# Bias transfers of the last layer issued by GpSimd instead of SyncE, and the order of work changed around four joints

### What is the reference?

```python
def L0(x, w):                       # base projection and low-rank experts
    out = jnp.einsum('btc,oc->bto', x, W_base) + b_base
    h = jnp.einsum('btc,erc->bter', x, As)
    return out + jnp.einsum('bter,eor,be->bto', h, Bs, w) * 2.0

def mlp(x, g, u, d):
    return jnp.einsum('bsi,ih->bsh', gelu(x @ g) * (x @ u), d)

def L1(x, router_logits):           # top 2 of 8 experts per batch, and a shared one
    w, sel = jax.lax.top_k(jax.nn.softmax(router_logits, axis=-1), 2)
    w = w / w.sum(axis=-1, keepdims=True)
    dense_w = jnp.zeros((B, E)).at[jnp.arange(B)[:, None], sel].add(w)
    out = sum(dense_w[:, e, None, None] * mlp(x, skill_gate[e], skill_up[e], skill_down[e]) for e in range(E))
    return out + mlp(x, shared_gate, shared_up, shared_down)

def L2(x, y):                       # one mixed weight matrix ("plane") per batch
    w_bot = jnp.einsum('bg,got->bot', y, weight * mask[None])
    return jnp.einsum('bnt,bot->bno', x, w_bot) + bias

def L3(x, onehot):                  # one of 8 experts per batch, with its biases
    e = jnp.argmax(onehot, axis=-1)
    up = jnp.einsum('bsd,bhd->bsh', x, W_up[e]) + b_up[e][:, None, :]
    gate = jnp.einsum('bsd,bhd->bsh', x, W_gate[e]) + b_gate[e][:, None, :]
    return jnp.einsum('bsh,bdh->bsd', silu(up) * gate, W_down[e]) + b_down[e][:, None, :]

x = x + L0(x, cond); x = x + L1(x, cond); x = x + L2(x, cond); x = x + L3(x, cond)
```

### Which lines change?

The 32 bias transfers of the last layer leave SyncE's program; GpSimd issues four of them behind each of its gathers 1 to 8. The late weights are laid out so that those of part 2 lie over gate and the first half of up, and wait for these copies alone; part 3 waits for the down copies. The columns of the plane mixing move from one constant array to another. Four orders change: in VectorE's table work, shared products 3 and 4 are done earlier; the addition of the loose slots goes to the end of its step; the late up matmul of the shared expert goes behind two projections; the last group of the last layer works in halves, and is turned ahead of the previous group's down.

```diff
@@ SyncE
             sp.wait_ge(tab3_ready, 1)
-            for part in range(4):
-                load_biases(part, experts3(part))
             write_planes(0)
             read_planes(0)
             write_planes(1)
+            e = experts3(0)
             read_planes(1)
             sp.wait_ge(mix_done, 2 * GB)
-            load_weights(0, experts3(0))
+            load_weights(0, e)
...
             for u in range(2):
                 sp.wait_ge(wg_ready[u], N1 // 2)
                 sp.wait_ge(wu_ready[u], N1 // 2)
+            load_weights(2, e)
+            e = experts3(3)
+            for u in range(2):
                 sp.wait_ge(wd_ready[u], N1 // 2)
-            load_weights(2, e)
-            load_weights(3, experts3(3))
+            load_weights(3, e)
@@ where the weights lie
-            home, at = (arena, (b + B // 4) % (B // 2)) if b < B // 2 else (late_w3, b - B // 2)
+            if b < B // 2:
+                home, at = arena, (b + B // 4) % (B // 2)
+            else:
+                home, at = late_w3, b % (B // 4) * 2 + (b >= 3 * B // 4)
@@ GpSimd
+            chosen = registers(pool, "chosen", GB)
+
+            def load_biases(q):
+
+                e = load(pool, chosen, tab_3[0:1, q * GB:(q + 1) * GB], EXPERT)
+                for j in range(GB):
+                    nc.gpsimd.dma_start(b3[j * S:(j + 1) * S, q, :], l3b_d[ds(e[j], 1)].rearrange("o p n -> p (o n)")
+                                        ).then_inc(in_b3, 16)
+
             pool.load(regs, slots(1))
             for i in range(1, LAST1):
                 gather(i, values(pool, regs, TOKEN))
                 pool.load(regs, slots(i + 1))
+                load_biases(i - 1)
             gather(LAST1, values(pool, regs, TOKEN))
+            load_biases(NG - 1)
@@ VectorE, the tables
+            shared_mult(3)
             link(V.tensor_reduce(mt[:], eq[:], AX, ALU.add))
             V.tensor_tensor(mb[:], mt[:], k("blk"), ALU.mult).then_inc(mb_ready, 1)
             link(V.tensor_tensor(wpick[:], eq[:], wd[:].unsqueeze(1).broadcast_to([B, SA, E]), ALU.mult))
-            shared_mult(3)
+            shared_mult(4)
             V.tensor_reduce(wrow[:], wpick[:], AX, ALU.add).then_inc(wrow_ready, 1)
...
-            shared_mult(4)
             dve.wait_ge(off_done, 1)
@@ VectorE, the loose slots
                 mult(1, i)
-                if i == LOOSE + 4:
-                    add_loose(values(dve, loose, TOKEN[0:GB]))
...
                 if i == LOOSE + 2:
                     dve.load(loose, tab_off[0:1, S1:SA])
+                if i == LOOSE + 4:
+                    add_loose(values(dve, loose, TOKEN[0:GB]))
@@ VectorE, after the tiles
             keep_x3(0)
+            keep_x3(1)
 
             dve.wait_ge(sh_gelu, LATE + 1)
             dve.wait_ge(sh_u, LATE + 1)
             V.tensor_tensor(hb[0][:], pu[0][:], gl[0][:], ALU.mult).then_inc(sh_h, 1)
-            keep_x3(1)
             keep_x3(2)
@@ VectorE, the last group (q == NG - 1; silu and the copy on ScalarE are halved likewise)
+                    V.tensor_tensor(ug[q % 2][:, 0:I3], pg[q % 2][:, 0:I3], b3[:, q, 0:I3], ALU.add).then_inc(ug_ready, 1)
+                    V.tensor_tensor(ug[q % 2][:, I3:], pg[q % 2][:, I3:], b3[:, q, I3:2 * I3], ALU.add
+                                    ).then_inc(last_gate, 1)
@@ TensorE, after the tiles
             mm(pg[0][:], shw[:, c * P:(c + 1) * P], x1[:, HT:T], start=True, stop=True).then_inc(sh_g, 1)
-            mm(pu[0][:], shw[:, I1 + c * P:I1 + (c + 1) * P], x1[:, HT:T], start=True, stop=True).then_inc(sh_u, 1)
...
             project2(0)
             project2(1)
+
+            mm(pu[0][:], shw[:, I1 + c * P:I1 + (c + 1) * P], x1[:, HT:T], start=True, stop=True).then_inc(sh_u, 1)
             turn(0)
             turn(1)
@@ TensorE, the end
+            turn_hidden(NG - 1)
             down3(NG - 2)
-            turn_hidden(NG - 1)
             down3(NG - 1)
```

More of the change, by code:

```diff
@@ L58 @@
                      ("blk", SA), ("spare", SA), ("tile", N1 + GB), ("neg_e", E)])
-SM, NSM = columns([("cond_er", B), ("cond_mix", GB * B), ("b_base", 1)])
+SM, NSM = columns([("cond_er", B), ("b_base", 1)])
 def constants():
@@ L111, in build @@
         exw = sb("expert_sb", [P, E, W1])
-        wide = sb("wide_sb", [P, 2 * P + 512 + 2 * GB])
+        wide = sb("wide_sb", [P, 3 * P + 512 + 2 * GB])
         eye, b_mix = wide[:, 0:P], wide[:, P:2 * P]
-        diag, diag_at = wide[:, 2 * P:2 * P + 512], wide[:, 2 * P + 512:]
+        cond_mix = wide[:, 2 * P:3 * P]
+        diag, diag_at = wide[:, 3 * P:3 * P + 512], wide[:, 3 * P + 512:]
         arena = sb("arena", [P, B // 2 * W3])
@@ L249, in build @@
         out_sent = sem("out_sent")
+        last_gate, last_silu, last_h3 = sem("last_gate"), sem("last_silu"), sem("last_h3")
+        last_ht_done, last_ht_ready = sem("last_ht_done"), sem("last_ht_ready")
         LAST1 = N1 // 2 - 1
@@ L302, in experts3 @@
                 return load(sp, regs, tab_3[0:1, part * (B // 4):(part + 1) * (B // 4)], EXPERT[0:1] * (B // 4))
[L304 to L308, removed]
             def load_weights(part, e):
@@ L487, in silu @@
                 past(act, h3_ready, max(q - 1, 0))
-                nc.scalar.activation(sl[q % 2], ug[q % 2][:, 0:I3], ACT.Silu).then_inc(silu_ready, 1)
+                if q == NG - 1:
+                    nc.scalar.activation(sl[q % 2][:, 0:P], ug[q % 2][:, 0:P], ACT.Silu).then_inc(silu_ready, 1)
+                    nc.scalar.activation(sl[q % 2][:, P:], ug[q % 2][:, P:I3], ACT.Silu).then_inc(last_silu, 1)
+                else:
+                    nc.scalar.activation(sl[q % 2], ug[q % 2][:, 0:I3], ACT.Silu).then_inc(silu_ready, 1)
             def turn_hidden(q):
@@ L492, in turn_hidden @@
                 past(act, y3_done, max(q - 1, 0))
-                nc.scalar.copy(ht[q % 2], pu[q % 2][:, 0:I3]).then_inc(ht_ready, 1)
+                if q == NG - 1:
+                    nc.scalar.copy(ht[q % 2][:, 0:P], pu[q % 2][:, 0:P]).then_inc(ht_ready, 1)
+                    act.wait_ge(last_ht_done, 1)
+                    nc.scalar.copy(ht[q % 2][:, P:], pu[1 - q % 2][:, P:I3]).then_inc(last_ht_ready, 1)
+                else:
+                    nc.scalar.copy(ht[q % 2], pu[q % 2][:, 0:I3]).then_inc(ht_ready, 1)
             turn(0)
@@ L647, in add_loose @@
                 for u in range(2):
-                    dve.wait_ge(y_added[u], (LOOSE + 4) * GB)
+                    dve.wait_ge(y_added[u], (LOOSE + 5) * GB)
                 for j in range(GB):
@@ L690, in add_blocks @@
                 past(dve, y_added[1 - u], (i + u) * GB)
-                if i * 2 + u == 2 * (LOOSE + 4):
+                if i * 2 + u == 2 * (LOOSE + 5):
                     dve.wait_ge(loose_added, GB)
@@ L750, in add_bias3 @@
                 past(dve, h3_ready, max(q - 1, 0))
-                V.tensor_tensor(ug[q % 2], pg[q % 2][:], b3[:, q, 0:2 * I3], ALU.add).then_inc(ug_ready, 1)
+                if q == NG - 1:
+                    V.tensor_tensor(ug[q % 2][:, 0:I3], pg[q % 2][:, 0:I3], b3[:, q, 0:I3], ALU.add).then_inc(ug_ready, 1)
+                    V.tensor_tensor(ug[q % 2][:, I3:], pg[q % 2][:, I3:], b3[:, q, I3:2 * I3], ALU.add
+                                    ).then_inc(last_gate, 1)
+                else:
+                    V.tensor_tensor(ug[q % 2], pg[q % 2][:], b3[:, q, 0:2 * I3], ALU.add).then_inc(ug_ready, 1)
             def mult3(q):
@@ L755, in mult3 @@
                 past(dve, ht_done, max(q - 1, 0))
-                V.tensor_tensor(h3[q % 2], sl[q % 2], ug[q % 2][:, I3:], ALU.mult).then_inc(h3_ready, 1)
+                if q == NG - 1:
+                    dve.wait_ge(last_gate, 1)
+                    V.tensor_tensor(h3[q % 2][:, 0:P], sl[q % 2][:, 0:P], ug[q % 2][:, I3:I3 + P], ALU.mult
+                                    ).then_inc(h3_ready, 1)
+                    dve.wait_ge(last_silu, 1)
+                    V.tensor_tensor(h3[q % 2][:, P:], sl[q % 2][:, P:], ug[q % 2][:, I3 + P:], ALU.mult
+                                    ).then_inc(last_h3, 1)
+                else:
+                    V.tensor_tensor(h3[q % 2], sl[q % 2], ug[q % 2][:, I3:], ALU.mult).then_inc(h3_ready, 1)
             def finish3(q):
@@ L886, in mix @@
                 if n == 0:
-                    pe.wait_ge(in_small, 16)
+                    pe.wait_ge(in_wide, 16)
                     pe.wait_ge(masked, 2)
@@ L896, in mix @@
                         rows = slice(r * S, (r + 1) * S)
-                        last = mm(pm[rr][j * B:(j + 1) * B, :], sm("cond_mix")[rows, j * B:(j + 1) * B],
+                        last = mm(pm[rr][j * B:(j + 1) * B, :], cond_mix[rows, j * B:(j + 1) * B],
                                   lm[rows, half * 512:(half + 1) * 512], start=True, stop=True)
@@ L988, in turn_hidden @@
                 for c in range(C3):
-                    last = nc.tensor.transpose(pu[q % 2][:, c * P:(c + 1) * P], h3[q % 2][:, c * P:(c + 1) * P], eye)
```

(14 more changed lines are left out.)

### Where does the old version spend its time?

The page is one execution under the profiler, slowest core; times in us unless marked ns, Lnnn a source line. Parts: engine busy times, 40 slices in busy tenths (PEclk is TensorE's granted clock), DMA queues, the critical chain, the costliest instruction groups (busy, mean ns, idle before and its releaser), DMA issues.

```text
span 116.3 us, 3119 instructions
## 1 busy us (share of the span) xinstructions
PE 108.1 (93%) x905; PEld 73.8 (63%) x905; DVE 75.1 (65%) x228; ACT 49.3 (42%) x95; POOL 18.2 (16%) x90
## 2 busy tenths in 40 slices
PE   5999999799999999999999999997999799999751
PEld 4433444134599679667699989997998233554321
DVE  1436688998736878869466665667665538786451
ACT  4230422212576453442765737764640703434230
POOL 4000000003522221022022222222200132211000
PEclk9999999999999999999999999999999999999997
DMA  3899999990899984368679929999999999999201
GB/s 96 252 371 409 429 420 427 412 381 31 296 415 409 233 208 132 103 169 227 180 159 178 346 71 209 195 376 399 399 397 395 401 402 401 404 396 341 84 23 45
DMA packets 15025, 32.64 MB, mean 281 GB/s; under 512 B 1793, under 2 KB 7073, under 8 KB 15009
## 3 DMA queue, kind: packets, MB, share of 16 engines
q1 hardware_dynamic: 15008, 32.46, 82.9%
HBM read 29.83 MB, written 2.62 MB: 279 GB/s over the span
## 4 chain that ended last, share of the span: by engine, by line
PE 61%; DMA 15%; DVE 9%; SPq 8%; issue 4%; ACT 1%; ACTq 0%; DVEq 0%
PE pg L856 14%; PE pu L862 13%; PE py L871 12%; DMA expert_sb<-l3w_dram 11%; SPq L313 6%; DMA lead_sb<-lead_dram 4%; PE pm L897 3%; PE py L835 3%; DVE hb L559 2%; PE pg L825 2%; PE pu L828 2%; PE py L803 2%; PE pm L908 2%; PE py L998 1%; PE pg L796 1%
## 5 line engine op out<-in xcount | busy, mean ns | idle before, releaser
L417 ACT COPY wt<-expert_sb 128x512 f32 x36 | 21.5, 617 | 10.2 <-PE pu L862 5.9
L376 POOL COPY xg<-x 128x32 f32 x72 | 12.3, 216 | 68.1 <-PE pu L862 41.6
L856 PEld LDWEIGHTS pg<-xg,wt 128*128 128x128 f32 x144 | 17.6, 192 | 5.7 <-issue 5.7
L856 PE MATMUL pg<-xg,wt 128*128 128x128 f32 x144 | 19.7, 280 | 0.6 <-issue 0.6
L678 DVE TENSOR_TENSOR hb<-pu,gl 128x512 f32<-128x512 f32 x18 | 12.4, 692 | 10.9 <-PE pu L862 6.6
L871 PE MATMUL py<-hb,wt 128*128 128x128 f32 x144 | 19.2, 276 | 0.0
L862 PE MATMUL pu<-xg,wt 128*128 128x128 f32 x144 | 19.0, 275 | 0.0
L695 DVE SCALAR_TENSOR_TENSOR x<-py,wslot,x 128x32 f32 x72 | 13.3, 244 | 7.0 <-PE py L871 5.3
L871 PEld LDWEIGHTS py<-hb,wt 128*128 128x128 f32 x144 | 17.5, 192 | 0.2
L862 PEld LDWEIGHTS pu<-xg,wt 128*128 128x128 f32 x144 | 17.5, 192 | 0.0
L430 ACT ACTIVATE gl<-pg 128x512 f32<-128x512 f32 x18 | 10.7, 596 | 9.5 <-PE pg L856 9.2
(11 more groups left out here) (138 smaller groups left out, 111.9 us busy)
## 6 DMA issues: line engine op xcount, KB each, us to landing
expert_sb<-expert_dram SPq DMA_DIRECT2D x8, 768.0 KB, 13.0
arena<-l3w_dram SPq DMA_DIRECT2D x16, 384.0 KB, 9.8
expert_sb<-l3w_dram SPq DMA_DIRECT2D x16, 384.0 KB, 8.8
arena<-expert_dram SPq DMA_DIRECT2D x4, 768.0 KB, 6.9
b<-l3b_dram SPq DMA_DIRECT2D x32, 80.0 KB, 2.9
mix_dram<-arena SPq DMA_DIRECT2D x16, 128.0 KB, 3.8
wmix<-mix_dram SPq DMA_DIRECT2D x4, 512.0 KB, 6.9
shared_sb<-shared_dram SPq DMA_DIRECT2D x1, 768.0 KB, 6.7
```

Of the source, the lines that this page charges most:

```text
L376: nc.gpsimd.tensor_copy(xg[u][:, j * S:(j + 1) * S], x1[:, ds(offs[u * GB + j], S)]).then_inc(xg_ready[u], 1)
L417: return nc.scalar.copy(wt[u][:, lo:lo + I1], exw[:, ds(e, 1), lo:lo + I1].rearrange("p o n -> p (o n)"))
L856: last = mm(pg[u][:, c * TT:(c + 1) * TT], wt[u][:, c * P:(c + 1) * P], xg[u][:], start=True, stop=True)
```

### How fast was the old version?

| | before |
|---|---|
| median of 3 runs | 117.85 us (117.36 to 119.39) |
| the profiled execution | 118.57 us, span 116.3 us |
| TensorE busy | 108.1 us (93%) |
| VectorE busy | 75.1 us (65%) |
| ScalarE busy | 49.3 us (42%) |
| GpSimd busy | 18.2 us (16%) |
| moved by DMA | 32.64 MB, mean 281 GB/s |
| granted clock of TensorE | 0.994 |

### Faster or slower?

Change in run time: +1.2%.

The changed kernel took 119.87 us (median of 4 runs, 119.11 to 120.09) beside 117.81 us for the kernel before (4 runs, 117.36 to 119.39). The ratio is 1.0124, with a 95% interval of 1.0074 to 1.0173: a little slower, where 113.9 us was forecast. The profiled execution took 119.88 us.

A forecast was written before the change was run, and what follows sets the result against it. TensorE was taken to set the pace through the middle (busy 93%), with weight transfers close to it in the last layer. Gains of 0.8 + 0.9 + 0.6 + 0.6 + 1.1 = 4.0 us gave 113.9 us, range 112.0 to 117.6.

The forecast's parts named there:

- The step that failed: SyncE's queue: freed of 20.66 us of bias issues, it starts planes and first weights several us earlier; 0.8 us gained.
- the only new cost: GpSimd, per pair of tiles: idles twice about 2.13 us, so four issues fit at about 1.05 us each at most.
- TensorE's waits in the middle: TensorE before the last group: small waits on the path should go, terms of 0.9, 0.6 and 0.6 us.
- The wait for the shared product: Product of shared part 3, moved ahead of VectorE's table work: TensorE's 0.92 us wait for it should go.
- the gap near 80 us: Gap at 80.38: should go as the loose additions move behind the step's other work; 0.64 us.
- the late up matmul moved into a wait: Up matmul of 1.02 us for two, moved into a wait behind the first projections: about 0.6 us net.
- The last group in halves: Last layer's last group: halves overlap and its transposes no longer queue behind the previous group's down projection; about 1.1 us together.
- GpSimd's issues: Four bias issues per pair of tiles, taken to fit GpSimd's idle time; SyncE needed 0.65 us for one.
- GpSimd's time as the only risk: If a GpSimd issue needs about 1.6 us, gathers fall behind and TensorE waits: about 120.5 us; chance of slower 0.11.

### Why was the prediction wrong?

The prediction put the time at 113.9 us, 4 us below the kernel before, and it came out at 119.87 against 117.81 us.

**The step that failed** is the first. With the biases issued by GpSimd, SyncE was to issue planes and weights several us earlier, which they did (the first weights by 6.05 us). From this the prediction took that the last weights come earlier too, and put 0.8 us for it into its sum, the 0.78 us for which the last weight had held TensorE. The time that the biases' own transfers take from the weights' stood in the sum as nothing, without a reason; the only new cost was to be GpSimd's time. In the changed kernel the last two groups waited 3.7 us for weights instead of 0.78. That 0.78 us was read as a small leftover. It was the sign of a limit: in the kernel before, the transfers ran at their full rate until shortly before the last group. The windows of before and of after show it (columns: busy time of PE, PEld, DVE, ACT and POOL, granted clock, DMA share, GB/s). Before:

```profile
78.00:82.00 4.00, 3.37 (x30) 3.20 (x29) 2.96 (x12) 2.29 (x4) 0.66 (x4) 1.00 1.04 399
...
102.00:106.00 4.00, 4.00 (x70) 2.10 (x62) 2.98 (x9) 1.69 (x6) 0.92 (x2) 1.00 1.03 397
```

After:

```profile
78.00:82.00 4.00, 4.00 (x38) 4.00 (x38) 2.93 (x11) 2.46 (x6) 3.22 (x12) 1.00 1.04 354
82.00:86.00 4.00, 4.00 (x39) 4.00 (x38) 2.94 (x11) 2.41 (x5) 2.09 (x4) 1.00 1.04 296
86.00:90.00 4.00, 3.75 (x38) 2.61 (x36) 2.22 (x10) 0.83 (x2) 0.00 (x0) 1.00 1.05 317
...
106.00:110.00 4.00, 1.87 (x26) 0.84 (x26) 1.31 (x3) 0.68 (x2) 0.00 (x0) 1.00 0.90 323
110.00:114.00 4.00, 3.49 (x27) 1.44 (x27) 1.41 (x5) 0.57 (x3) 0.00 (x0) 0.57 0.05 14
```

In both, the DMA share is full from 78 to 106 us. Before, it carried weights at about 400 GB/s. After, it carried weights and biases together at 296 to 354 GB/s until 90 us, and about 400 again once the biases were through.

**The main cause of the measured outcome** is that the biases' transfers were moved in time, from the stretch between 31 and 52 us, where SyncE issued them, in among the weights. DMA had room in that stretch: from 41 to 46 us its share was 0.72 with biases alone to move, and 0.19 in the changed kernel. Behind the gathers the last 16 of the 32 are issued from 65.66 to 84.7 us. That is the stretch in which DMA is full and sets the end. From the issue of the last plane reads to the start of the last group the kernel needs 41.1 us without biases there and 47.7 us with them; 5.1 us of the 16 DMA engines' time are the biases' own, and the weights and planes took 2.3 us more than alone. So the 5.3 us by which the plane reads came earlier (62.86 for 68.14) were more than used up, and the last group began 1.2 us later than before (110.51 for 109.31). What shows it:

- With the biases left out of the changed kernel it took 114.46 us, ratio 0.9647, and no group waited for a weight.
- With the biases issued by SyncE in its idle time, ahead of the plane writes and between them and the last reads, the same bytes and all else as changed, it took 115.23 us, ratio 0.9707. The first weights were issued 2.6 us later than in the changed kernel and the last group began 3.9 us earlier.
- With only the bias issues moved to GpSimd, in the kernel before, the ratio was 1.0149 (1.0062 to 1.0237), beside 1.0124 (1.0074 to 1.0173) for the whole change: this part alone makes a loss of that size.
- With the biases on SyncE ahead of the planes, as before, and the rest changed, the ratio was 0.9901: the other parts make no loss, and gain only 1% while the weights come as late as before.

The Trainium skill says in "DMA: Bandwidth & Descriptors", section "Issuing engines are not separate DMA queues", that transfers started by the scalar, sync or gpsimd engine "will ultimately run on the same 16 DMA engines and interleave with each other, regardless of the engine that started them". The traces agree: a second issuing engine gave the biases a queue of their own, and they took 5.1 us of the engines' time in the stretch of the weights. The same page of the Trainium skill, section "SWDGE vs HWDGE vs iDMA", says that each DMA engine takes turns between the two kinds of queue (the hardware one that SyncE's issues feed and the software one of GpSimd's). That fits the landing times, 6.0 us for a bias and 15.1 us for an early weight after the change (medians; 2.9 and 9.8 before), though no run here was made for it.

**TensorE's waits in the middle: right.** The wait for the shared product (0.92 us) and the gap near 80 us went, and the late up matmul moved into a wait. TensorE reached the last layer's first group at 92.98 instead of 94.78 us. The forecast for these was 2.1 us, the lead measured 1.8 us. But a lead on an engine that then waits for data is worth nothing: after the change it was given back in waits of 1.70 and 2.01 us for weights.

**The last group in halves: right, with a size off.** From the start of its up and gate to the end of the span there were 7.0 us before (109.31 to 116.3) and 6.3 us with the biases in SyncE's idle time (106.57 to 112.9). The gain is 0.7 us, and 1.1 was forecast. In the changed kernel itself it took 7.6 us (110.51 to 118.1), in which TensorE's granted clock was 0.57 in the mean from 110 to 114 us, most of it at the lower of its two levels, 1.2 GHz instead of 2.4; one set of matmuls took 1.92 us instead of 1.06. TensorE had stood idle for 1.70 and 2.01 us just before. This comes on top of the late weights in the profiled execution, by an estimated 1.3 us (7.6 less 6.3). It is not the cause of the median: one of the four executions of the changed kernel had a clock of 1.000 and took 119.86 us.

**GpSimd's issues: right that they fit.** At most 1.05 us for one was the room, and four took 2.23 us, 0.56 us each, with mostly 1.34 us more before the first: 0.9 us each with it. TensorE waited for no gather. With eight behind a gather, twice as many, they no longer fit: one wait of 2.22 us in the trace.

**The late weights over gate and up first:** they were issued 2.67 us earlier than before, and it brought nothing. With only this part undone they were still issued at 84.63 us instead of 84.42, so it accounts for 0.2 us of the 2.67 at most by these two traces; the ratio was then 1.0045 against 1.0124, with intervals that overlap. At that time the DMA engines still had early weights in their queues: an early weight took 15.1 us to land, and the last of them was issued from 76.7 to 80.4 us.

**Summed up:** with the biases out of the way (left out, or moved in SyncE's idle time) the change is worth 3 to 3.5%, near the 4.0 us (3.4%) of the forecast, but only then, as the gains on TensorE need the last weights to come some 3 us earlier too. The transfer of the biases in the full stretch took the gain away and 1.2% more. The range, whose upper end was 117.6 us, was drawn for GpSimd's time as the only risk.

### What carries over to other kernels?

A transfer has an issue slot and a time on the DMA engines, and moving the one moves the other. Before issues go to another engine, look at the DMA share and GB/s in the windows where they will then run: if that stretch is full up to the last landing, what is put there moves the end, as the 6.5 us here show, and a small wait for the last transfer can be a limit and no leftover. Small, early-known transfers belong where DMA is idle, even if the queue that issues them is the busy one: 24 biases ahead of the planes delayed the first plane write by 2.0 us (47.04 for 45.02) and, with the last eight behind the plane writes, the kernel was 3% faster than before.

### What did the runs show of the hardware that was not expected?

- The biases are dear for their size, on either queue. On GpSimd's queue 20 transfers of 80 KB, each to 32 partitions, took 5.9 us of all 16 DMA engines (11.8% of 60 to 110 us), 278 GB/s, where weights of 384 KB ran at about 400. In the kernel before, where SyncE issued them and from 43 to 51 us they moved alone, 1.01 MB took 45.2% of 8 us, 279 GB/s. So the lower rate comes with these transfers and not with GpSimd's queue:

```profile
q1 hardware_dynamic: 581, 1.01, 45.2%
```

- A GpSimd issue held the engine for about 0.5 us, and the first of four, behind a load of its registers, mostly came 1.34 us after the work before it. GpSimd's gather copies grew from 216 to 240 ns in the mean.
- TensorE's clock fell after idle times of about 2 us, in some cases only: after waits of 1.70 and 2.01 us it fell to half (a set of 1.92 us), after one of 2.22 us in the middle of the tiles it fell too, and after waits of 2.40 and 1.99 us, with the biases back on SyncE, the next sets took 1.06 and 1.07 us, at full clock. With the late weights after the down copies it fell after waits of 1.17 and 1.93 us (a set of 1.94 us).
